# Grouped experts: each token's two rows scattered to its experts' rows, run in 23 tiles of 512 rows, gathered per sequence

## What was changed

The expert stage no longer visits every expert for every token. During the first attention the router picks two experts for each token, counts them, and gives each pair a slot; expert `e` owns 4096 rows of a buffer in HBM, and GpSimd scatters each normalised token to its two rows with indirect transfers. The buffer is cleared before, 80 writes of 256 KB. The split weights are also written to HBM, with each expert's scale, shift and biases beside them. The stage then runs 23 tiles of 512 rows: the first tile of each expert, and 15 more whose row block and expert are read at run time from a table that VectorE computes. Each tile loads its tokens (256 KB) and its expert's weights (two loads of 528 KB), and stores its result over its own rows. In the second attention each sequence's two rows per token are gathered by indirect transfers, weighted by the gates on VectorE and added to `x` on GpSimd. Two of four rounded halves `HH` are now copied on VectorE and not computed by ScalarE, and the tokens' high half moves from GpSimd to ScalarE. The loops over sequences are unrolled.

```diff
+CAP = NB * T
+TILE = 512
+BLOCKS = NE * CAP // TILE
+PER = CAP // TILE
+EXTRA = (2 * NB * T - NE) // TILE
+TILES = NE + EXTRA
+HALF_W = 2 * HID + 8
...
-ROUTE_AT = {(NB - 1, 2): 0, (NB - 1, 6): 1, (NB - 1, 9): 2, (NB - 1, 11): 3, (NB - 1, 13): 4, (NB - 1, 15): 5,
-            (NB, 5): 6}
-ROUTE_BESIDE = {1: 8, 2: 9, 3: 10, 4: 11}
...
-BESIDE = {0: ((-2, 0), (-2, 1)), 1: ((-2, 2), (-2, 3)), 2: ((-2, 4), (-2, 5)), 3: ((-2, 6), (-2, 7), (-2, 8)),
-          4: ((-2, 9), (-2, 10)), 5: ((-2, 11),), 6: ((-1, 0), (-1, 1)), 7: ((-1, 2), (-1, 3))}
-FIRST_UNIT = 4
...
+ROUTED = {**MISC, 15: ("zT", "tokens"), 0: ("lr", "logits")}
...
+            if u == 14 and 0 <= b < NE:
+                v.wait_ge(w_high, b + 1)
+                if b >= 2:
+                    v.wait_ge(w_out[b % 2], b // 2 * 32)
+                for k in range(2):
+                    c = slice(k * HID, (k + 1) * HID)
+                    ins = nc.vector.tensor_tensor(
+                        WST[:, b % 2, (2 * k + 1) * HID:(2 * k + 2) * HID], WS[:, b % 2, c],
+                        WST[:, b % 2, 2 * k * HID:(2 * k + 1) * HID].bitcast(F32), ALU.subtract)
+                ins.then_inc(w_low, 1)
...
+        def clear_rows(sp, b, u):
+
+            k = (b + 1) * UNITS + u
+            if 0 <= k < ROWBLOCKS:
+                if k == 0:
+                    sp.wait_ge(z_clear, 1)
+                sp.dma_start(RS[k * TILE:(k + 1) * TILE, :].rearrange("(p i) d -> p (i d)", p=128),
+                             NOTHING).then_inc(z_cleared, 16)
...
+        def scatter(pool, n, k):
+
+            pool.wait_ge(r_slot, (n + 1) * SLOT_LINKS)
+            if n == 0 and k == 0:
+                pool.wait_ge(z_cleared, ROWBLOCKS * 16)
+            for i in range(NT):
+                pool.indirect_dma_start(RS, bass.IndirectOffsetOnAxis(ap=SLOT[:, n, k, i:i + 1], axis=0),
+                                        ZB[:, n % 3, i, :], None).then_inc(r_scattered[n % 3], 16)
...
+        def route_gpsimd(pool, b, u):
+            n = b - 2
+            if u == 3 and 0 <= n < NB:
+                rstd_of(pool, ROUTE1, eps5, r_stats1, (n + 1) * 2, r_rstd1, n * 2)
+                normalise(pool, ROUTE1, lambda i: xcols(n, i), lambda i: ZA[:, i, :], r_rstd1, (n + 1) * 2, r_ln1)
+            if u == 7 and 0 <= n < NB:
+                rstd_of(pool, ROUTE2, eps6, r_stats2, (n + 1) * 2, r_rstd2, n * 2)
+                if n >= 3:
+                    pool.wait_ge(r_scattered[n % 3], n // 3 * 2 * NT * 16)
+                normalise(pool, ROUTE2, lambda i: ZA[:, i, :], lambda i: ZB[:, n % 3, i, :],
+                          r_rstd2, (n + 1) * 2, r_ln2)
+            if u == 13 and 0 <= b - 3 < NB:
+                gates(pool, b - 3)
+            if u == 2 and 0 <= b - 4 < NB:
+                slots(pool, b - 4)
+            if u in (5, 10) and 0 <= b - 4 < NB:
+                scatter(pool, b - 4, int(u == 10))
...
+        def moe_tensor(pe):
...
+            for i in range(-2, TILES + 1):
+                if is_tile(i + 1):
+                    hidden(i + 1)
+                if is_tile(i - 1):
+                    back(i - 1)
+                if is_tile(i + 2):
+                    tokens_t(i + 2)
+                if is_tile(i):
+                    output(i)
...
+            def gelu(n, k):
+                act.wait_ge(e_h_ps, n * HB + k + 1)
+                if n:
+                    act.wait_ge(e_hl, (n - 1) * HB + k + 1)
+                nc.scalar.activation(H[:, k, :], hidden_bank(k), ACT.Gelu, bias=bias1(n, k)).then_inc(e_h, 1)
+                if k < 2:
+                    if n >= 2:
+                        act.wait_ge(e_y_ps, n - 1)
+                    nc.scalar.activation(HH[:, n % 2, k, :], hidden_bank(k), ACT.Gelu,
+                                         bias=bias1(n, k)).then_inc(e_hh, 1)
...
+            def tokens_high(n):
+                act.wait_ge(e_zf, n + 1)
+                if n >= 2:
+                    act.wait_ge(e_h_ps, (n - 1) * HB)
+                nc.scalar.activation(ZH[:, n % 2, :], ZF[:, :], ACT.Copy).then_inc(e_zh, 1)
+
+            for i in range(-2, TILES + 1):
+                if is_tile(i - 1):
+                    out_t(i - 1)
+                for k in range(HB):
+                    if is_tile(i + 1):
+                        gelu(i + 1, k)
+                if is_tile(i + 2):
+                    tokens_high(i + 2)
...
+        def moe_gpsimd(pool):
+            for n in range(TILES):
+                pool.wait_ge(e_zh, n + 1)
+                if n >= 2:
+                    pool.wait_ge(e_h_ps, (n - 1) * HB)
+                pool.tensor_tensor(ZL[:, n % 2, :], ZF[:, :], ZH[:, n % 2, :].bitcast(F32),
+                                   ALU.subtract).then_inc(e_zl, 1)
...
+            def tokens(n):
+                v.wait_ge(e_t_ps, n + 1)
+                v.wait_ge(e_w1[n % 2], loaded_count(n))
+                if n:
+                    v.wait_ge(e_zl, n)
+                par = WB1[:, n % 2, 2 * HID:2 * HID + 2].bitcast(F32)
+                nc.vector.tensor_scalar(ZF[:, :], PV[:, :], par[:, 0:1], par[:, 1:2], ALU.mult,
+                                        ALU.add).then_inc(e_zf, 1)
...
+                if k < 2:
+                    v.wait_ge(e_hh, n * 2 + k + 1)
+                else:
+                    v.wait_ge(e_h, n * HB + k + 1)
+                    nc.vector.tensor_copy(HH[:, n % 2, k, :], H[:, k, :]).then_inc(e_hc, 1)
+                    v.wait_ge(e_hc, n * 2 + k - 1)
+                nc.vector.tensor_tensor(HL[:, n % 2, k, :], H[:, k, :], HH[:, n % 2, k, :].bitcast(F32),
+                                        ALU.subtract).then_inc(e_hl, 1)
...
+            for i in range(-2, TILES + 1):
+                if is_tile(i + 1):
+                    leftovers(i + 1, 0)
+                if is_tile(i - 1):
+                    back(i - 1)
+                if is_tile(i + 1):
+                    leftovers(i + 1, 1)
+                if is_tile(i + 2):
+                    tokens(i + 2)
+                for k in (2, 3):
+                    if is_tile(i + 1):
+                        leftovers(i + 1, k)
...
+            def load_first(n):
+                if n >= 2:
+                    sp.wait_ge(e_h_ps, (n - 1) * HB)
+                    sp.wait_ge(e_h, (n - 1) * HB)
+                    sp.wait_ge(e_hh, (n - 1) * 2)
+                sp.dma_start(WB1[:, n % 2, :].bitcast(F32),
+                             WD[bass.ds(expert(n) * 128, 128), 0:HALF_W]).then_inc(e_w1[n % 2], 16)
...
+            for k in range(3):
+                sp.wait_ge(r_scattered[k], (NB + 2 - k) // 3 * 2 * NT * 16)
+            for n in range(2):
+                load_tokens(n)
+            sp.wait_ge(r_table, TABLE_LINKS)
+            for i in range(-2, TILES + 1):
+                if is_tile(i - 1):
+                    store(i - 1)
+                if is_tile(i + 4) and i + 4 >= 2:
+                    load_tokens(i + 4)
+                if is_tile(i + 3) and i + 3 >= 2:
+                    load_first(i + 3)
+                if is_tile(i + 2) and i + 2 >= 2:
+                    load_second(i + 2)
...
+        def fetch(pool, n):
+
+            if n == 0:
+                for k in range(2):
+                    pool.wait_ge(e_st[k], (TILES + 1 - k) // 2 * 16)
+            if n >= 2:
+                pool.wait_ge(c_sum, n - 1)
+            for k in range(2):
+                for i in range(NT):
+                    pool.indirect_dma_start(YG[:, n % 2, k, i, :], None, RS,
+                                            bass.IndirectOffsetOnAxis(ap=SLOT[:, n, k, i:i + 1], axis=0)
+                                            ).then_inc(c_in[n % 2], 16)
...
+        def combine(v, n):
+
+            v.wait_ge(c_in[n % 2], (n // 2 + 1) * 2 * NT * 16)
+            if n:
+                v.wait_ge(e_x, n)
+            for i in range(NT):
+                ins = nc.vector.tensor_scalar(YM[:, i, :], YG[:, n % 2, 0, i, :], GATE[:, 0, n, i:i + 1], 0.0, ALU.mult,
+                                              ALU.add)
+            ins.then_inc(c_mixed, 1)
+            v.wait_ge(c_mixed, n + 1)
+            for i in range(NT):
+                ins = nc.vector.scalar_tensor_tensor(out=YM[:, i, :], in0=YG[:, n % 2, 1, i, :],
+                                                     scalar=GATE[:, 1, n, i:i + 1], in1=YM[:, i, :],
+                                                     op0=ALU.mult, op1=ALU.add)
+            ins.then_inc(c_sum, 1)
+            v.wait_ge(c_sum, n + 1)
+            stats_of(v, ROUTE1, lambda i: YM[:, i, :], c_stats, n * 2)
...
+        def add(pool, n):
+
+            rstd_of(pool, ROUTE1, eps5, c_stats, (n + 1) * 2, c_rstd, n * 2)
+            normalise(pool, ROUTE1, lambda i: YM[:, i, :], lambda i: YM[:, i, :], c_rstd, (n + 1) * 2, c_ln)
+            pool.wait_ge(c_ln, n + 1)
+            xb = X[:, n * T:(n + 1) * T]
+            pool.tensor_tensor(xb, xb, YM[:, :, :].rearrange("p i d -> p (i d)"), ALU.add).then_inc(e_x, 1)
...
```

(126 more changed lines are left out.)

1058 lines of the change are left out of this document (453 added, 605 removed).

## What the kernel has to compute

```python
logits = _ln(xf, router_ln_scale, router_ln_bias) @ router_w.T + router_b
probs = jax.nn.softmax(logits, axis=-1)
topw, topi = jax.lax.top_k(probs, 2)
topw = topw / jnp.sum(topw, axis=-1, keepdims=True)
gates = zeros((4096, 8)).at[arange(4096)[:, None], topi].set(topw)
# per expert: D = 128, H = 512
h = gelu(_ln(xf, ls, lb) @ W1.T + B1)      # exact gelu
y = h @ W2.T + B2
out = einsum('te,etd->td', gates, ys)
```

## Where the time went without the edit

| what | value |
|---|---|
| runs | 1415.21, 1412.46, 1404.33 us, median 1412.46 |
| profiled execution | 1417.56 us, its span 1415.7 us |
| mean granted TensorE clock | 0.91 |
| busy TensorE, VectorE, ScalarE, GpSimd | 85%, 78%, 64%, 46% of the span |
| traffic | 46.48 MB read from and 12.45 MB written to HBM |

### Its profile

The page is one execution under the profiler, slowest core; times in us unless marked ns, Lnnn a source line. Parts: engine busy times, 40 slices in busy tenths (PEclk is TensorE's granted clock), DMA queues, the critical chain, the costliest instruction groups (busy, mean ns, idle before and its releaser), DMA issues. The chain is left out here.

```text
span 1415.7 us, 27004 instructions
## 1 busy us (share of the span) xinstructions
PE 1199.6 (85%) x8946; PEld 648.4 (46%) x8946; DVE 1098.0 (78%) x2083; ACT 907.9 (64%) x1756; POOL 647.8 (46%) x801
## 2 busy tenths in 40 slices
PE   2789999999898767999999998658988988989875
PEld 0123222222222456787778776424444444445453
DVE  3869888789788688999999998855665656657567
ACT  1267777777777557788888886415555555656742
POOL 2422542542325474555555557824365364422345
PEclk9889999999999679899999999958899898989867
DMA  4422111111200001111111111121111111110001
GB/s 130 132 95 58 46 46 47 54 40 46 57 13 2 1 24 31 47 45 44 46 48 47 44 44 38 37 65 37 39 33 31 38 38 28 36 45 7 3 8 53
DMA packets 59531, 60.97 MB, mean 43 GB/s; under 512 B 12296, under 2 KB 49928, under 8 KB 59144
## 3 DMA queue, kind: packets, MB, share of 16 engines
q1 hardware_dynamic: 59416, 59.50, 14.7%
HBM read 46.48 MB, written 12.45 MB: 42 GB/s over the span
## 5 line engine op out<-in xcount | busy, mean ns | idle before, releaser
L632 DVE TENSOR_REDUCE MX<-PS 128x2 f32<-128x1024 f32 (+3 forms) x512 | 518.5, 1017 | 196.4 <-PE PS L471 123.9
L541 ACT ACTIVATE arena<-PS 128x512 f32<-128x512 f32 (+3 forms) x1024 | 477.3, 518 | 268.7 <-PE PS L441 155.5
L431 PE MATMUL PS<-ops 50*128 50x512 bf16 (+3 forms) x1024 | 316.1, 366 | 51.8 <-DMA ops<-MT 31.2
L461 PE MATMUL PS<-ops 48*128 48x512 bf16 (+3 forms) x1024 | 312.4, 367 | 19.7 <-DVE MX L632 10.0
L418 PE MATMUL PV<-arena,VO 128*32 128x512 f32 (+3 forms) x2048 | 252.0, 567 | 1.2 <-ACT arena L541 1.2
L1081 DVE TENSOR_TENSOR HL<-arena,HH 128x512 fp32r<-128x512 f32 x256 | 231.2, 936 | 0.0
L1281 ACT ACTIVATE arena<-PS,W 128x512 f32<-128x512 f32 x256 | 177.0, 692 | 74.1 <-DVE HL L1081 43.2
L461 PEld LDWEIGHTS PS<-ops 48*128 48x128 bf16 x1024 | 82.3, 96 | 261.5 <-issue 191.6
L1285 ACT ACTIVATE HH<-PS,W 128x512 fp32r<-128x512 f32 x256 | 177.2, 692 | 0.0
L565 POOL TENSOR_TENSOR MS<-zero,MX 128x16 bf16<-128x16 f32 x64 | 13.7, 214 | 333.3 <-DVE MX L632 332.2
L1166 POOL TENSOR_TENSOR ZH<-ZF,zero 128x512 fp32r<-128x512 f32 x64 | 83.4, 1303 | 147.8 <-DVE ZF L1073 147.7
(11 more groups left out here) (156 smaller groups left out, 1892.9 us busy)
## 6 DMA issues: line engine op xcount, KB each, us to landing
G<-gates SPq DMA_DIRECT2D x64, 256.0 KB, 3.2
scratch_q<-SPL SPq DMA_DIRECT2D x48, 128.0 KB, 2.4
ops<-scratch_q SPq DMA_DIRECT2D x128, 48.0 KB
ops<-scratch_q SPq DMA_DIRECT2D x128, 32.0 KB
ops<-MT SPq DMA_DIRECT2D x256, 2.0 KB
W<-w_dram SPq DMA_DIRECT2D x2, 2048.0 KB, 10.4
scratch_k<-SPL SPq DMA_DIRECT2D x24, 128.0 KB, 2.4
ops<-scratch_k SPq DMA_DIRECT2D x64, 48.0 KB
```

The costliest lines, as they stand in the source:

```text
L431: return pe.matmul(ONE_B[j][:, q0(t):T], KO[r, bi % 2, keys_at(h), t * 128:(t + 1) * 128], QO[r, bi % 2, h // 2, q0(t):T], start=True, sto ...
L461: return pe.matmul(PAIR_A[j // 2][:, at:at + keys(i)], QO[r, bi % 2, h // 2, i * 128:(i + 1) * 128], KO[r, bi % 2, keys_at(h), 0:keys(i)], ...
L541: nc.scalar.activation(P[:, u % 4, 2 * half + j, q0(t):T], ONE_B[j][:, q0(t):T], ACT.Exp).then_inc(S["p_ready"], 1)
L632: nc.vector.tensor_reduce(MX[:, bi % 2, g, i, :].rearrange("p (r k) -> p r k", r=2)[:, :, j // 2], PAIR_A[j // 2].rearrange("p (r s) -> p ...
```

## Measured

The kernel now needs 2.5% more time.

The changed kernel takes 1447.49 us, median of 4 runs (1445.52 to 1448.75), against 1410.6 us of the kernel before on the same chips: a ratio of 1.0248, 95% interval 1.0215 to 1.028. It is slower by 2.5%.

What follows compares the result with a forecast made beforehand. VectorE was taken to bound the dense expert stage, and a 7.8 us loop each new tile. From 1412 us, 228 were subtracted and 145 added back, giving about 1330 us, with a range of 1240 to 1400 us.

Steps and rivals of the forecast that it cites:

- The dense stage was bound by VectorE: Dense expert stage before the change: 64 tiles of 6.4 us each, 408 us, VectorE busy 68.7 of 70 us.
- a loop over ScalarE, GpSimd and TensorE of 7.8 us: New expert tiles: each closes a loop of about 7.8 us, so 23 tiles take 180 us.
- 228 were forecast: Expert stage: it gives up 228 us when 64 tiles become 23.
- Its own four terms: New tile's loop: six Gelus 4.2 us, next tokens' high half 0.7 us, low half 1598 ns, first three matmuls 1.2 us.
- 145 us come back: Stages outside the expert tiles: added work and serial stretches return 145 us of the 228 us saved.
- 35 in the first attention: First attention: statistics, top-k, weight splits, transposes, 80 clearing writes and scatters ahead of GpSimd's maximum splits add about 35 us.
- 40 in the routing stretch: Between first attention and tiles: three routing steps follow in one chain, plus 40 us.
- 55 in the refill: Between tiles and second attention: stores, gathers, combine and the first projection step run serially, plus 55 us.
- 15 in the second attention: Second attention: gathers and adds on GpSimd stretch it by 15 us.
- It ends slower if each indirect transfer holds GpSimd for 2.5 us: Both attentions: GpSimd's in-order work stalls TensorE by another 120 us, about 1450 us; slower by over 1% had chance 0.08.
- 80 clearing writes on the queue of the operand loads: First attention: these writes share the queue that brings the operands, one part of the about 35 us added there.

## Review

### Why the prediction was wrong

The prediction said 1330 us, faster, in a range of 1240 to 1400. The kernel takes 1447 us. **The main cause: 128 indirect transfers, each holding GpSimd for about 1.26 us, stand in order inside the chains that feed TensorE, and cost 139 us.** With plain transfers of the same bytes, issued by ScalarE to and from fixed rows (so that tokens no longer reach their experts), the kernel takes 1309 us and is 7% faster than before; with the same plain transfers and GpSimd kept at additions of zeros for about as long in the same places it takes 1430 us.

- *The dense stage was bound by VectorE, and a tile of the new one by a loop over ScalarE, GpSimd and TensorE of 7.8 us.* Right in size. In the steady part the new tiles follow one another every 7.74 to 7.82 us, and the stage gave up 235 us where 228 were forecast. In its links the loop was partly another, and two errors cancelled: the six Gelus followed one another at shorter intervals than their length and took 3.6 us, not 4.2, and ScalarE then waited 1.0 us for the scaling of the next tokens on VectorE (0.81 us), which the prediction did not have. Its own four terms add up to 7.7 us.
- *145 us come back: 35 in the first attention, 40 in the routing stretch between it and the tiles, 55 in the refill between the tiles and the second attention, 15 in the second attention.* This is the step that failed: 264 us came back, 60, 80, 67 and 56 in these four and 2 behind them. The terms count scatters and gathers in, but hold no price for an indirect transfer's time on GpSimd; the prediction said itself that no row gave one. With plain transfers in their place the four terms measure 42, 39, 35 and 11 us, 127 in all, so the sum without that price was about right, with some luck, since a refill 20 us shorter than forecast makes up for the first attention. The price that was left out is the 139 us by which plain transfers shortened the span; the sum lacked only 119 us, since its four terms were nearly 20 us too high otherwise.
- *It ends slower if each indirect transfer holds GpSimd for 2.5 us, 120 us more.* The mechanism was the right one, put into a case with a small chance, and the hold was half of that. It was enough because most of it came through: 139 of about 161 us, 86%, where the prediction let 120 of 320 us through (128 x 2.5). Idle time on an engine that works in order is not slack when the next engine waits for its next item. Eight gathers between two splits, 10 us of GpSimd, lengthened each of three steps of the second attention by 10 to 12 us. It was not so everywhere: of about 40 us of transfers in each of four stages, the plain transfers took 40 us off the routing stretch, 33 off the refill and 46 off the second attention, but 17 off the first attention. In the routing stretch a part was not hold: at its end 6.6 us went by while the last scatter landed and the first tile's tokens were loaded and prepared, which ran beside the additions of zeros in the kernel with those. That 1447 us is close to the 1450 named for this case is luck, half the hold and a larger share of it.
- *80 clearing writes on the queue of the operand loads add to the first attention.* Right in kind: with 47 of them left out and the other 33 moved ahead of the steady steps, the first attention took 440 us between its first and last exponential, against 459, but began 10 us later. Of the 42 us that the first attention is still longer than before once the transfers are plain, about half stands between the steps for these writes; the rest was not taken apart. Nor were the 39 us of routing chain and 35 us of refill that remain with plain transfers: moving the normalisations to VectorE took 8 and 4 us off these two stretches, the attentions were as much longer in that run, and the total stayed at 1308 us.

The Trainium skill, "GPSIMD Engine Reference", section "When to use GPSIMD", says that data-dependent gathers and scatters are GpSimd's and that its own processors write the descriptors of the transfers issued there. The trace fits: each transfer of 128 rows kept GpSimd busy for 0.96 to 0.99 us in the mean, and the profile lists their 8.40 MB in a queue of its own, `software_dynamic`. "DMA: Bandwidth & Descriptors" of the Trainium skill, section "SWDGE vs HWDGE vs iDMA", says that transfers issued from ScalarE or SyncE have their descriptors made in hardware. The run with plain transfers from ScalarE agrees: the same bytes stand in a queue `hardware_dynamic`, and GpSimd's busy time fell from 696 to 568 us.

### What to carry to other kernels

Price work that is added to an in-order engine at its full length wherever a chain through that engine feeds the bottleneck, however idle the engine's mean share is; look at its timeline and at what stands behind the place of insertion. Here the full length was near the cost in three stages of four and over twice the cost in the other. Grouping by expert trades matmuls for descriptors: 64 tiles of 6.4 us became 23 of 7.8 us, against 128 indirect transfers, two serial stretches and a refilled pipeline, so count the stretches in which the matmul engine will wait before counting the matmuls that go. A test that settles such a case is cheap: take the suspected work away, and then put the same hold back with work that does nothing else; see what the stand-in does to its neighbours.

### What the runs showed of the hardware

An indirect transfer of 128 rows of 512 bytes held GpSimd for 0.95 to 0.96 us in the median, the first of a group for 1.0 to 1.2 us, with about 0.3 us before the next, whether it scattered or gathered. A scatter landed 2.2 us after its start.

Work of GpSimd stretched instructions of VectorE that began under it. Each row gives count, min/median/max ns, and first and last start in us; the first is of the kernel before, the others are of the kernel after:

```profile
L1081 DVE TENSOR_TENSOR HL<-arena,HH x256: 655/680/1790, 501.6 to 909.0; 128x512 fp32r<-128x512 f32 x128
```

```profile
L1222 DVE CAST HH<-H x46: 414/419/1494, 638.9 to 809.9; 128x512 fp32r<-128x512 f32 x46
...
L1224 DVE TENSOR_TENSOR HL<-H,HH x92: 679/692/695, 636.3 to 810.3; 128x512 fp32r<-128x512 f32 x92
```

The subtraction that forms `HL`, with two inputs in SBUF, has a mean of 936 ns in the dense stage, but that mean mixes two lengths: 193 of the 256 took 0.66 to 0.74 us and 63 took 1.2 to 1.8 us. Each of the 63 began while GpSimd was in an instruction (52 of them in the subtraction `ZL`, 1.6 us), and all but one ended 0.54 to 0.55 us after that instruction did; of the others none began during `ZL`, and 30 began under other, mostly small, instructions of GpSimd and were not stretched. In the new tiles no `HL` began under GpSimd and none is stretched, but the copy into `HH`, with one input, is: 0.41 to 0.42 us alone, 1.49 us in each of the 22 cases in which it began during `ZL`, whose end it outlasted by 0.3 us. The Trainium skill, "GPSIMD Engine Reference", section "Specifications", says that GpSimd shares its SBUF interfaces with VectorE and that instructions with two SBUF inputs contend. The 63 long subtractions fit that.

In the two stretches with TensorE busy 10 of 80 and 15 of 85 us its granted clock was 0.50 and 0.54, near the lower of its two levels (1.2 of 2.4 GHz); among the tiles, with TensorE busy 56 and 60 of 70 us, it was 0.96 and 1.00.
